# Selection and stream stages of an eight-batch kernel: shared memory for x's tiles, other places for some work

### Which function is being tuned?

```
B, S, D = 8, 256, 1024                       # x and ctx are (8, 256, 1024) float32
mask  = top 154 of the 256 channels of ctx, for each batch and column
xn    = layernorm(x)
a, b  = mask * xn, (1 - mask) * xn           # channel max and mean of each -> conv of 7 taps
x = x + a * gate(a) + b * gate(b)            # gate = sigmoid(relu(batchnorm(conv(max, mean))))
x = x + ffn(layernorm(x))                    # 8 low-rank heads, softmax router
x = x + softmax(layernorm(x) @ ctx^T) @ ctx
x = x + layernorm(x) @ W_base.T + b_base + low-rank experts (top 2 of 8)
```

### What does the change do?

- `resid`, the sixteen tiles of x for the second stage, is allocated before the first stage, and xn, up_in, shut, cruc and keys become views of it. Tiles 0 to 3 of x are loaded into it during the first stage instead of at the start of the second.
- The low part of W_base's last 128 rows is made by VectorE in the ramp of the second stage, and turned there.
- The sums and squares of x's rows of batches 0 and 1 are made by VectorE (bn_stats) instead of ScalarE.
- ctx of batch 0 is loaded in eight DMAs of 256 columns each instead of two, and waited for piece by piece; its row sums come from TensorE (as for the other batches) instead of VectorE.
- Copies of batch 1's first keys, the bands, first_aim(1) and the splits of the weights change places.

```diff
+        resid = sb("resid", [P, NT, D])         
+        b_last = resid[:, 11, :]
...
+        xn = [resid[:, 2 + h, :] for h in range(CH)]
+        up_in = [resid[:, 4 + i, :] for i in range(2)]
+        shut, cruc = in_tiles(6), in_tiles(8)
+        keys = [in_tiles(10 + 2 * j) for j in range(3)]
...
-        SPLIT_IN = {(0, 0): (0,), (0, 1): (1, 2), (1, 0): (3,)}
+        SPLIT_IN = {(0, 0): (0, 1), (0, 1): (2,), (1, 0): (3,)}
+        BY_VECTOR = 2
...
-            sp.dma_start(c_in[0][1][:, :], ctx_in[0, P:2 * P, :]).then_inc(c_loaded[0][1], 16)
+            for n in range(4):
+                cols = slice(n * GROUP, (n + 1) * GROUP)
+                sp.dma_start(c_in[0][1][:, cols], ctx_in[0, P:2 * P, cols]).then_inc(c_first[n], 16)
...
+            load_tile(0)
+            load_tile(1)
             for j in range(2):
                 sp.wait_ge(c_turned, 4 * (B - 2 + j) + 4)
                 load_base(2 * j)
...
             turn_base_lo(2)
+            sp.wait_ge(x_turned, 4 * B)
+            sp.wait_ge(x_summed, B)
+            load_tile(2)
+            load_tile(3)
             turn_base_hi(4)
-            for o in range(3, DC):
+            for o in range(3, DC - 1):
                 turn_base_lo(o)
...
+                    if (b, c, i) == (0, 0, 0):
+                        copy_keys(1, (0, 1))
-                if real(b):
+                if real(b) and b >= BY_VECTOR:
                     sum_x_rows(b)
-                if real(b + 1):
+                if real(b + 1) and b >= 1:
                     copy_keys(b + 1, (0, 1))
-                if real(b):
+                if real(b) and b >= BY_VECTOR:
                     square_x_rows(b)
...
+            turn_keys(0, (0, 1))
             pe.wait_ge(scale_in, 1)
             pe.matmul(scale_ps[:, :], ones[:, :], scale_mv[:, 1:2], start=True, stop=True).then_inc(scale_all, 1)
-            for h in range(CH):
-                pe.wait_ge(c_loaded[0][h], 16)
-            turn_keys(0, range(4))
+            turn_keys(0, (2,))
+            pe.wait_ge(c_first[3], 32)
+            sum_keys(0)
+            turn_keys(0, (3,))
...
+            def x_rows_stats(b):
+                for h in range(CH):
+                    dve.wait_ge(x_loaded[b % 2][h], 16 * (b // 2) + 16)
+                    for k in range(2):
+                        last = dve.bn_stats(x_bn[:, h, k, :], x_in[b % 2][h][:, k * HALF:(k + 1) * HALF])
+                    link(last)
+                for h in range(CH):
+                    last = dve.bn_aggr(x_mv[:, h, :], x_bn[:, h, :, :])
+                link(last)
...
-            for n in range(4):
-                dve.wait_ge(keys_copied, n + 1)
-                last = dve.tensor_reduce(row_sum[:, 2 * n:2 * n + 2], keys[0][:, 2 * n:2 * n + 2, :], AX_X, ALU.add)
-            link(last)
...
-            dve.wait_ge(b_hi, DC)
-            dve.wait_ge(b_lo_turned[1], 48)
-            dve.tensor_tensor(b_lo_rows[1], b_in[7], b_hi_rows[1], ALU.subtract).then_inc(b_lo_last, 1)
             dve.wait_ge(z_act, 1)
...
                 nl.turn_hi(sp, 1, 0, (l_projected, 1))
                 nl.turn_lo(sp, 1, 0, (l_projected, 1))
+                turn_last_base()
                 load_x(5)
...
-            for t in range(4):
-                load_x(t)
             turn_keys(0)
...
                 add_gated(2)
+                last_base_lo()
                 low_rank_max(0)
```

More of the change, by code:

```diff
@@ L86, in build_kernel @@
         b_hi_turned, b_lo_turned = sems("b_hi_turned"), sems("b_lo_turned")
+        b_hi, b_lo_last = sem("b_hi"), sem("b_lo_last")
+        b_hi_rows, b_lo_rows = ([halves(x_in[0][h])[:, s, :] for s in range(2)] for h in range(2))
+        r_x_loaded = sems("r_x_loaded", 4)
+        resid = sb("resid", [P, NT, D])
+        b_last = resid[:, 11, :]
         mask = sb("mask", [P, B, DC, C], U8)
@@ L93, in build_kernel @@
         phase_channels(nc, sb, ps, sem, sems, locals())
-        resid = sb("resid", [P, NT, D])
         phase_stream(nc, sb, ps, sem, sems, locals())
@@ L110, in phase_channels, with in_tiles @@
         x_in, c_in = env["x_in"], env["c_in"]
-        xn = [sb(f"xn{h}", [P, D], F32, scope) for h in range(CH)]
-        keys = [sb(f"keys{j}", [P, DC, C], F32, scope) for j in range(3)]
+        resid = env["resid"]
+        def in_tiles(t):
+            return resid[:, t:t + 2, :].rearrange("p t (v c) -> p (t v) c", c=C)
+        xn = [resid[:, 2 + h, :] for h in range(CH)]
+        up_in = [resid[:, 4 + i, :] for i in range(2)]
+        shut, cruc = in_tiles(6), in_tiles(8)
+        keys = [in_tiles(10 + 2 * j) for j in range(3)]
         key_rows = [[keys[(B - k) % 3][:, 4 * s:4 * s + 4, :].rearrange("p u c -> p (u c)") for s in range(2)] for k in (3, 2)]
[L115 to L118, removed]
+        b_in = [c_in[0][0][:, :], c_in[0][1][:, :], c_in[1][0][:, :], c_in[1][1][:, :]] + key_rows[0] + [key_rows[1][0], env["b_last"]]
+        b_hi_rows, b_lo_rows = env["b_hi_rows"], env["b_lo_rows"]
         fold = sb("fold", [P, DC, C // 2], F32, scope)
         cruc_half = [cruc[:, 4 * s:4 * s + 4, :].rearrange("p u c -> p (u c)") for s in range(2)]
-        up_in = [sb(f"up_in{i}", [P, D], F32, scope) for i in range(2)]
         w_in = [cruc_half[0], xn[0], cruc_half[1], xn[1], up_in[0], up_in[1]]
@@ L135, in phase_channels @@
         count = sb("count", [P, DC], F32, scope)
-        row_sum = sb("row_sum", [P, DC], F32, scope)
         level = sb("level", [P, DC], F32, scope)
@@ L153, in phase_channels @@
         x_sq = sb("x_sq", [P, CH], F32, scope)
+        x_bn = sb("x_bn", [P, CH, 2, 6], F32, scope)
+        x_mv = sb("x_mv", [P, CH, 2], F32, scope)
         shift = sb("shift", [P, CH], F32, scope)
@@ L188, in phase_channels @@
         x_loaded, c_loaded = ([sems(f"{n}{j}") for j in range(2)] for n in ("x_loaded", "c_loaded"))
+        c_first = sems("c_first", 4)
+        GROUP = 2 * P
         x_summed_up, x_mean, x_stats, x_eps, x_rstd, x_shift, x_normed = (
@@ L206, in phase_channels @@
         base_hi, base_lo, W_base = env["base_hi"], env["base_lo"], env["W_base"]
-        b_scaled, b_hi, b_lo, b_lo_last = (sem(f"b_{n}") for n in ("scaled", "hi", "lo", "lo_last"))
+        b_scaled, b_lo = (sem(f"b_{n}") for n in ("scaled", "lo"))
+        b_hi, tile_loaded = env["b_hi"], env["r_x_loaded"]
         b_hi_turned, b_lo_turned = env["b_hi_turned"], env["b_lo_turned"]
@@ L251, in load_x, with load_tile @@
                     sp.dma_start(x_in[b % 2][h][:, :], x[b, h * P:(h + 1) * P, :]).then_inc(x_loaded[b % 2][h], 16)
+            def load_tile(t):
+                sp.dma_start(resid[:, t, :], x[t // CH, t % CH * P:(t % CH + 1) * P, :]).then_inc(tile_loaded[t], 16)
             def load_base(o):
@@ L260, in turn_base_lo @@
             def turn_base_lo(o):
[L261 to L264, removed]
+                sp.wait_ge(b_lo, o + 1)
                 sp.dma_start_transpose(base_lo[:, :, o * P:(o + 1) * P], b_lo_rows[o % 2]).then_inc(b_lo_turned[o % 2], 16)
-            sp.dma_start(c_in[0][1][:, :], ctx_in[0, P:2 * P, :]).then_inc(c_loaded[0][1], 16)
+            for n in range(4):
+                cols = slice(n * GROUP, (n + 1) * GROUP)
+                sp.dma_start(c_in[0][1][:, cols], ctx_in[0, P:2 * P, cols]).then_inc(c_first[n], 16)
             load_keys(1)
@@ L316, in _ @@
         def _(act):
-            act.dma_start(c_in[0][0][:, :], ctx_in[0, 0:P, :]).then_inc(c_loaded[0][0], 16)
+            for n in range(4):
+                cols = slice(n * GROUP, (n + 1) * GROUP)
+                act.dma_start(c_in[0][0][:, cols], ctx_in[0, 0:P, cols]).then_inc(c_first[n], 16)
             def hi_of_up(n):
@@ L363, in square_x_rows @@
             def square_x_rows(b):
-                act.wait_ge(x_summed_up, CH * b + CH)
+                act.wait_ge(x_summed_up, CH * (b - BY_VECTOR) + CH)
                 act.activation(mean_x[:, CH * b:CH * b + CH], x_sum[:, :], ACT.Copy, scale=-1.0 / D).then_inc(x_mean, 1)
@@ L551, in turn_keys @@
                 for n in groups:
+                    if b == 0:
+                        pe.wait_ge(c_first[n], 32)
                     if 4 * b + n >= 2:
@@ L560, in sum_keys @@
             def sum_keys(b):
-                for h in range(CH):
-                    pe.wait_ge(c_loaded[b % 2][h], 16 * (b // 2) + 16)
+                for h in range(CH if b >= 1 else 0):
+                    pe.wait_ge(c_loaded[b % 2][h], 16 * ((b - 1) // 2) + 16)
                 if b >= 1:
@@ L665, in hold @@
                 return made["n"]
-            dve.wait_ge(c_loaded[0][0], 16)
+            for n in range(2):
+                dve.wait_ge(c_first[n], 32)
             dve.bn_stats(scale_stats[:, :], c_in[0][0][:, 0:HALF]).then_inc(tail, 1)
@@ L672, in _, with make_band @@
             dve.tensor_scalar(ms[:, :], scale_ps[:, :], KS * KS / P, None, ALU.mult).then_inc(scale_ms, 1)
[L673 to L676, removed]
+            def make_band(ch, taps_of):
+                if 0 in taps_of:
```

(45 more changed lines are left out.)

### Where does the old version spend its time?

The page is one execution under the profiler, slowest core; times in us unless marked ns, Lnnn a source line. Parts: engine busy times, 40 slices in busy tenths (PEclk is TensorE's granted clock), DMA queues, the critical chain, the costliest instruction groups (busy, mean ns, idle before and its releaser), DMA issues.

```text
span 645.5 us, 10413 instructions
## 1 busy us (share of the span) xinstructions
PE 499.9 (77%) x3202; PEld 343.0 (53%) x3202; DVE 484.1 (75%) x1546; ACT 415.3 (64%) x1054; POOL 210.6 (33%) x268
## 2 busy tenths in 40 slices
PE   4444746663565333677999999999999999999996
PEld 4444746563565233444565666556566655665542
DVE  2867979996989956887787887787788777656341
ACT  4999989998999876766456654654665454323210
POOL 1203614632635351142422622422433325212220
PEclk9556656657655655698999999999999999999999
DMA  8334373033116589459588587596595694664220
GB/s 298 132 130 88 77 163 130 8 128 131 65 68 173 106 186 215 97 126 207 121 189 165 156 176 168 140 182 178 114 227 135 143 167 103 138 120 99 65 62 36
DMA packets 182483, 87.36 MB, mean 135 GB/s; under 512 B 170753, under 2 KB 170753, under 8 KB 182417
## 3 DMA queue, kind: packets, MB, share of 16 engines
q1 hardware_dynamic: 182272, 86.09, 56.8%
q10 hardware_dynamic: 144, 0.52, 0.3%
HBM read 40.45 MB, written 8.39 MB: 76 GB/s over the span
## 4 chain that ended last, share of the span: by engine, by line
PE 46%; DVE 6%; SPq 6%; DMA 3%; issue 1%; ACT 1%; POOL 0%; ACTq 0%; DVEq 0%; POOLq 0%
PE pair_ps L1044 31%; PE bank L1044 8%; PE l_small L1044 3%; DVE turned_ps L1770 2%; DVE resid L1777 2%; PE q_small L1044 2%; SPq L1229 2%; PE turned_ps L1383 1%; SPq L1106 1%; SPq L1232 1%; SPq L1110 1%; DMA nl_lo<-nl_lr 1%; DMA nl_hi<-nl_hr 1%; DMA nf_lo<-nf_lr 1%; DMA nq_lo<-nq_lr 1%
## 5 line engine op out<-in xcount | busy, mean ns | idle before, releaser
L340 ACT ACTIVATE compared<-keys,lower 128x256 bf16<-128x256 f32 x256 | 126.1, 494 | 10.0 <-DVE lower L743 5.9
L1044 PE MATMUL pair_ps<-base_hi,nf_hi 128*128 128x512 f16 x256 | 97.6, 381 | 2.6 <-DVE resid L1693 2.6
L1044 PE MATMUL pair_ps<-base_lo,nf_hi 128*128 128x512 f16 x256 | 97.4, 380 | 0.0
L1044 PE MATMUL pair_ps<-base_hi,nf_lo 128*128 128x512 f16 x256 | 97.3, 380 | 0.0
L588 PE MATMUL sums_ps<-ones,xn 128*128 128x1 f32 x256 | 55.7, 352 | 33.8 <-DVEq L887 26.3
L588 PEld LDWEIGHTS sums_ps<-ones,xn 128*128 128x128 f32 x256 | 55.2, 332 | 34.6 <-issue 27.1
L1310 POOL TENSOR_TENSOR resid<-resid,bias_bc 128x1024 f32<-128x1024 f32 x16 | 37.7, 2357 | 63.5 <-ACT turned_ps L1097 63.5
L340 ACT ACTIVATION_READ_ACCUMULATOR compared<-keys,lower 128x1 f32 x256 | 47.8, 187 | 0.0
L1567 ACT ACTIVATE gate<-mask,coef,dcoef 128x128 f32<-128x128 uint8 x120 | 47.5, 482 | 0.0
L1081 POOL TENSOR_SCALAR nf_ve<-nf_mv 128x1 f32<-128x1 f32 x16 | 3.7, 229 | 122.7 <-DVE nf_mv L1076 122.6
L1044 PEld LDWEIGHTS pair_ps<-base_hi,nf_hi 128*128 128x128 f16 x256 | 25.2, 98 | 30.6 <-DVE resid L1693 4.1
(11 more groups left out here) (292 smaller groups left out, 1454.3 us busy)
## 6 DMA issues: line engine op xcount, KB each, us to landing
x_in<-in_x_dram SPq DMA_DIRECT2D x16, 512.0 KB, 4.2
x_in<-in_ctx_dram SPq DMA_DIRECT2D x16, 512.0 KB, 4.3
resid<-in_x_dram SPq DMA_DIRECT2D x16, 512.0 KB, 4.3
out_dram<-resid SPq DMA_DIRECT2D x16, 512.0 KB, 3.0
c_in<-in_ctx_dram SPq DMA_DIRECT2D x15, 512.0 KB, 6.5
c_in<-in_L_ffn_W_base_dram SPq DMA_DIRECT2D x4, 512.0 KB, 6.6
keys<-in_L_ffn_W_base_dram SPq DMA_DIRECT2D x4, 512.0 KB, 5.1
c_in<-in_ctx_dram ACTq DMA_DIRECT2D x1, 512.0 KB, 4.6
```

The costliest lines, as they stand in the source:

```text
L340: last = act.activation(compared[b % 2][:, u, :], keys[b % 3][:, u, :], ACT.Sign, bias=lower[b % 3][:, u:u + 1], accum_out=signs[b % 3][:, ...
L1044: last = pe.matmul(acc, w, m, start=(first and n == 0), stop=(final and n == len(pairs) - 1))
```

### How long did it take before?

| what | before |
|---|---|
| median of 3 runs | 645.79 us (644.70 to 647.37) |
| the profiled execution's own time | 647.32 us |
| its span in the trace | 645.5 us |
| busy: TensorE, VectorE, ScalarE, GpSimd | 499.9, 484.1, 415.3, 210.6 us |
| ctx's first tile landed, first statistic on VectorE starts | 5.30 us |
| first count pass on ScalarE starts | 12.49 us |
| first count pass of batch 1 starts | 28.19 us |
| the last two transposes of the first stage (base_lo, W_base rows 6 and 7) hold SyncE's queue | 234.25 to 236.97 us |
| first instruction of the second stage | 237.63 us |
| hi rows of the second stage's first norm ready on ScalarE | 247.99 us |

### What did the forecast say?

ScalarE was taken to bound the first stage, SyncE's queue the barrier and ramp, and a nearly full TensorE the rest. 4 + 9.2 - 2.5 + 1.3 + 1.7 = 13.7 us off 645.8 gave 632.1 us, between 628 and 638 us.

### What happened to the run time?

Run time went down by 0.64%.

| | before | after |
|---|---|---|
| median | 645.26 us (6 runs, 644.63 to 647.37) | 641.68 us (6 runs, 639.31 to 643.37) |
| ratio | | 0.9936, 95% interval 0.9915 to 0.9957 |
| span of the profiled execution | 645.5 us | 641.6 us |
| first count pass on ScalarE | 12.49 us | 9.78 us |
| first search of the nearest keys on VectorE (batch 0) | 53.1 us | 46.2 us |

The kernel is faster by 3.6 us, 0.6%, where 13.7 us were forecast. The lead over the kernel before is 2.7 us at the first count pass, 6.9 us at batch 0's search, 3.6 us at batch 6's, 4.15 us at the barrier, 7.2 us at the first transpose of the ramp and 4.1 us at its fifth tile. From there on it stays at 4.0 us to the end, so both losses lie before 300 us. The second stage as a whole, from its first instruction to the end of the profiled execution, takes 407.9 us before and 408.1 us after: the ramp's gain is lost again inside it.

What follows compares the result with a forecast made beforehand.

Steps and rivals of the forecast that it cites:

- the first one: First stage: ScalarE sets the pace, busy 26.75 of 27.00 us, VectorE 25.32; gains there should reach the end.
- 4 + 9.2 - 2.5: First stage: start 4 us, row statistics 9.2 us, 2.5 us given back by later keys and a busy VectorE; 10.5 us gained.
- The row statistics: First stage, batches 0 and 1: sums, squares and small instructions leave ScalarE, 9.2 us; VectorE takes about 4 us for each.
- The start: Opening: transposes start while ctx still lands and row sums leave VectorE, so the first count pass comes about 4 us earlier.
- The barrier: End of first stage: one of two last transposes leaves SyncE, with VectorE's 1.2 us subtraction: 1.3 us gained.
- The ramp: Start of second stage: without four loads the first norm's transpose waits for its rows alone: 2.2 us, 1.7 kept.
- The cause that was named for a loss there: Ramp: the last low part's transpose comes back there, so only 1.7 of 2.2 us are kept.
- The rival: VectorE, with 8 us more, falls behind for good and the displaced transpose stalls the ramp's queue: 650 us; chance of slower 0.02.

### Why was the prediction wrong?

The time was forecast at 632.1 us with a range from 628 to 638 us, and it is 641.7 us. The direction held; the step that failed is the first one, that ScalarE sets the pace of the first stage and that what is taken from it comes out at the end. A smaller one failed too: none of the 1.7 us forecast for the ramp of the second stage reached the end.

**The main cause.** ScalarE counts against thresholds that VectorE steers. In the new kernel VectorE stops for 3.2 to 4.8 us in four of the first stage's steps, at or just behind a branch over the selection's long fallback, while 8 KB of its code is loaded among the loads of x and ctx. The old kernel's pauses are as long in sum (14.6 against 15.0 us), but most of their time passed while ScalarE still had work: it waited 5.9 us for thresholds. After the change ScalarE arrives earlier and waits 11.9 us. With the fallback left out, the new kernel takes 627.9 us and the old one 639.8 us: the change is then worth 12.0 us, with the branch 3.6 us. With the branch kept and the code behind it cut to an eighth, the new kernel takes the same 627.9 us. So it is the code that is jumped over, and neither the flag's read nor the branch. Whether its length or the place where the jump lands decides isn't shown: some steps have no pause behind the same jump.

The Trainium skill, page "Runtime: NRT & Kernel Launch", section "Instruction fetch mechanics", says that a taken branch whose target lies outside the code at hand must wait for a DMA of that code before execution goes on. The traces agree: each of the new kernel's four pauses holds an instruction transfer, and 41 such transfers became 32 when the block was cut. The same section gives blocks of 16 KB; TensorE's are that in these traces, VectorE's are 8 KB.

**The stretch that misled.** In the old kernel's trace a row of busy times from 119 to 146 us, with ScalarE at 26.75 of 27.00 us, was read as the pace of all steps. Most of it lies in a step with a pause of only 1.31 us. The steps of the kernel before last 25.4, 24.4, 21.2, 23.1, 25.9 and 24.0 us, and two lines in the views of waits were worth more than the busy share: ScalarE waited 5.9 us for VectorE's thresholds, and VectorE stood 13.3 us in four pieces for "issue". Without the branch the reading would have been right: the old kernel's steps, all but the last, then take 22.4 us with ScalarE busy for 22.3 us. The forecast's sums fit that case: they have 10.5 us gained by the end of the first stage (their own terms, 4 + 9.2 - 2.5, add up to 10.7), and with the branch left out of both kernels the lead is 10.0 us at the last mask; with the branch it is 2.8 us there.

**The row statistics.** It was forecast that 9.2 us of ScalarE's work in batches 0 and 1 bring 6.7 us net. They leave ScalarE as forecast, and with them and the earlier start batch 0's search comes 6.9 us earlier; but the lead falls to 3.6 us by batch 6. With the statistics alone put back on ScalarE, batch 0's search, which lies ahead of the first pause, comes 2.6 us later, the second stage 0.9 us later, and the kernel took 641.65 us against 641.68 us: this part of the change is worth nothing that can be measured in the time as long as the pauses stand. What it is worth without them wasn't run.

**The start.** 4 us were forecast, 2.7 us came (first count pass at 9.78 us instead of 12.49 us). The threshold is 3.8 us earlier, but the pass starts behind the fourth copy of the keys, which ends at 9.75 us.

**The barrier.** 1.3 us were forecast, and it is 1.4 us: the first matmul of the map's convolution starts 2.8 us earlier (222.4 against 225.2 us), the second stage 4.15 us earlier. With that transpose and its subtraction put back at the end of the first stage alone the kernel took 643.3 us, 1.6 us more. Here the step was right in mechanism and size.

**The ramp.** 1.7 us were forecast, from four loads that no longer stand in front of the first norm's transpose. At that transpose the gain is larger, 7.2 - 4.15 = 3.0 us. But by the fifth tile it is gone, and nothing of it comes back: from its first instruction to the end of the profiled execution the second stage takes 407.9 us in the old kernel and 408.1 us in the new one. The lead is 7.0 us at the third tile's hi rows, 5.3 us at the fourth's and 4.1 us at the fifth's. The cause that was named for a loss there, the transpose that was moved into the ramp, isn't it: with it put back the third to the fifth tile took 27.4 us, against 27.5 us.

Between the third and the fourth tile a transfer of TensorE's code fell into the third tile's transpose, which took 6.1 us instead of the old kernel's 4.4 us. With TensorE's code moved by 111 small matmuls it took 4.4 us again, and the two tiles were 9.2 us apart instead of 10.1 us (8.4 us in the old kernel). So this transfer costs about 1.0 us of the 2.9 us, and what makes up the other 0.7 us between these two tiles is open. Between the fourth and the fifth tile the fourth tile's transpose took 5.5 us instead of 4.3 us. It stayed at 5.6 us with the 111 matmuls and was 4.7 us with the row statistics back on ScalarE. In the three traces with 5.4 to 5.6 us two 8 KB code transfers fall into it, the first at its issue; in the five others, with 4.3 to 4.7 us, it is one or none. No run was made to test that, and the cause of this part stays open.

**The rival.** The forecast's way to a slower end was that VectorE, with 8 us more of work, falls behind for good. VectorE is what the steps wait for, but by its pauses and not by more work: from batch 2 on it is busy for 21.3 us in a step of 21.9 us and in one of 26.6 us.

### What carries over to other kernels?

When two engines feed each other, look at steps one by one and not at one stretch: if the same work takes 21 us in one step and 26 us in the next, the time hangs on something that no busy share shows, and work taken from the other engine turns into waiting. A rare fallback is not free because it is never entered: keep the block that the branch jumps over short, for which a loop instead of an unrolled body would be the next thing to try (it wasn't tried here). After moving code, look where the instruction transfers fall before explaining a slower DMA by the data that was moved, and take the time tile by tile: a stretch that is 3.1 us shorter as a whole had only 1.0 us of that behind the transfer that was moved.

### What did the runs show of the hardware?

- A jump over eight unrolled column groups costs VectorE pauses of up to 4.9 us; over one group it costs nothing measurable. In the pauses of 3.2 us and more the DMA engines were at least 63% busy; the one during which they moved nothing was 1.47 us long. That the load of the DMA makes the pause longer wasn't tested by a run. In all nine pauses of the two kernels VectorE starts again 1.5 to 2.0 us behind the end of an 8 KB instruction transfer that itself takes 0.3 to 0.5 us. In all the branch cost 6.1 us of 645.9 us in one kernel and 13.8 us of 641.7 us in the other, with the same block jumped over.
- A 16 KB transfer of TensorE's code can hold up a DMA transpose of another queue: 6.1 us to landing instead of 4.4 us, with a hole of some 1.2 us in which almost no data moves. At the first tile's hi transpose it is 4.5 or 4.6 us in the five traces in which such a transfer starts 1.9 to 2.2 us behind the issue, and 3.1 us in the two in which none falls there.
- The pauses differ between kernels with the same code in the first stage's steps: the kernel with 111 matmuls more at the end of the first stage has four of 16.9 us in sum, the one without them 15.0 us.
